# Transposing the normalised h in float32r, from raw copies made by SBUF-to-SBUF transfers

**Profile.** One profiled execution on the slowest core, in us unless ns is written; L12 is line 12 of the kernel. 1 busy time (PEld: TensorE's weight loads), 2 busy tenths in 40 slices (PEclk: granted clock), 3 DMA queues, 4 the chain that ended last, 5 costly groups with the idle time before them and its releaser, 6 DMA issues.

```text
span 788.0 us, 22463 instructions
## 1 busy us (share of the span) xinstructions
PE 758.0 (96%) x8127; PEld 633.2 (80%) x8127; DVE 652.4 (83%) x1934; ACT 365.7 (46%) x737; POOL 389.9 (49%) x703
## 2 busy tenths in 40 slices
PE   5699999999999999999999999999999999999994
PEld 4477888888888888888888888888888888888773
DVE  4379878899888889888888988888898888898772
ACT  2244445454454544445545454454544545444332
POOL 4245555545545454555645455555455465544431
PEclk9899999999999999999999999999999999999998
DMA  5000000000000000000000000000000000000000
GB/s 155 13 16 15 15 15 27 30 28 27 23 3 27 27 27 27 27 13 13 27 27 27 27 27 6 20 27 27 27 27 27 0 27 27 13 13 13 15 15 27
DMA packets 20889, 19.12 MB, mean 24 GB/s; under 512 B 2688, under 2 KB 20864, under 8 KB 20864
## 3 DMA queue, kind: packets, MB, share of 16 engines
q1 hardware_dynamic: 20864, 18.78, 7.6%
HBM read 10.39 MB, written 8.39 MB: 24 GB/s over the span
## 4 chain that ended last, share of the span: by engine, by line
PE 93%; DVE 3%; POOL 1%; issue 1%; ACT 1%; DMA 0%; SPq 0%; POOLq 0%; DVEq 0%; ACTq 0%
PE bank_K L312 15%; PE bank_R L312 14%; PE bank_V L312 14%; PE bank L312 7%; PE bank L432 6%; PE bank_T L323 6%; PE bank_KV L312 5%; PE bank_Q L312 5%; PE bank_KV L418 4%; PE bank L408 4%; PE bank_KV L445 2%; PE bank_Q L445 2%; PE bank_KV L450 2%; PE bank_Q L450 2%; PE bank L323 2%; PE bank_Q L394 2%
## 5 line engine op out<-in xcount | busy, mean ns | idle before, releaser
L312 PE MATMUL bank_K<-f_xk,wkT 128*128 128x256 f32 x512 | 126.5, 392 | 4.3 <-DVE f_xk L692 4.3
L312 PE MATMUL bank_R<-wrT,f_xr 128*128 128x256 f32 x512 | 123.2, 384 | 0.0
L312 PE MATMUL bank_V<-wvT,f_ka 128*128 128x256 f32 x512 | 121.3, 380 | 0.0
L935 POOL TENSOR_TENSOR x<-x,f_t 128x512 f32<-128x512 f32 x32 | 44.0, 1376 | 144.9 <-DVE f_t L704 144.9
L312 PEld LDWEIGHTS bank_K<-f_xk,wkT 128*128 128x128 f32 x512 | 97.9, 197 | 17.7 <-DVE f_xk L692 5.0
L312 PEld LDWEIGHTS bank_R<-wrT,f_xr 128*128 128x128 f32 x512 | 96.8, 194 | 15.1
L312 PEld LDWEIGHTS bank_V<-wvT,f_ka 128*128 128x128 f32 x512 | 94.9, 190 | 11.9
L692 DVE SCALAR_TENSOR_TENSOR f_xk<-f_d,muk,f_hT 128x256 f32<-128x256 f32 x128 | 85.1, 706 | 3.4
L692 DVE SCALAR_TENSOR_TENSOR f_xr<-f_d,mur,f_hT 128x256 f32<-128x256 f32 x128 | 84.8, 720 | 0.0
L522 ACT ACTIVATE f_hT<-bank_T 128x512 f32<-128x512 f32 x64 | 38.2, 597 | 85.7 <-PE bank_T L323 85.7
L941 POOL TENSOR_TENSOR h2b<-h,bo_rep 128x512 f32<-128x512 f32 x32 | 43.8, 1369 | 41.2 <-ACT h L502 41.2
(11 more groups left out here) (131 smaller groups left out, 1617.1 us busy)
## 6 DMA issues: line engine op xcount, KB each, us to landing
x_in<-in_L_attn_x_dram SPq DMA_DIRECT2D x32, 256.0 KB, 2.7
out_dram<-x SPq DMA_DIRECT2D x32, 256.0 KB, 2.2
wk_raw<-in_L_ffn_W_k_dram SPq DMA_DIRECT2D x1, 256.0 KB, 3.0
wr_raw<-in_L_ffn_W_r_dram SPq DMA_DIRECT2D x1, 256.0 KB, 3.9
wv_raw<-in_L_ffn_W_v_dram SPq DMA_DIRECT2D x1, 256.0 KB, 3.9
wq_raw<-in_L_attn_Wq_dram SPq DMA_DIRECT2D x1, 256.0 KB, 3.1
wo_p<-in_L_attn_Wo_dram SPq DMA_DIRECT2D x8, 32.0 KB, 3.8
bq_rep<-in_L_attn_bq_dram SPq DMA_DIRECT2D x1, 128.0 KB, 3.3
```

What stands on the lines that cost most here:

```text
L312: last = mm(out_of, lhs_of(ci), rhs_of(ci), start=ci == 0, stop=ci == CI - 1)
L935: g_.tensor_tensor(x3[:, q], x2[:, q], f2.t1[:], ALU.add).then_inc(f2.s["y"], 1)
```

**Timings so far.**

- median of 3 runs: 787.8 us (787.26 to 788.05)
- profiled execution: its time, its span: 789.75 us, 788.0 us
- TensorE matmuls busy: 758.0 us (96% of the span), 8127 instructions
- TensorE weight loads busy: 633.2 us (80%)
- VectorE busy: 652.4 us (83%)
- ScalarE busy: 365.7 us (46%)
- GpSimd busy: 389.9 us (49%)
- share of TensorE in the chain that ended last: 93%
- mean DMA rate: 24 GB/s

**Computes.**

```python
x = x + 0.5 * ffn(layernorm(x))
x = x + attn(layernorm(x))
x = x + 0.5 * ffn(layernorm(x))

def ffn(h):                       # token shift, then a gated square of a ReLU
    prev = shift_by_one_token(h)
    xr, xk = mu_r * h + (1 - mu_r) * prev, mu_k * h + (1 - mu_k) * prev
    return sigmoid(xr @ W_r.T) * (relu(xk @ W_k.T) ** 2 @ W_v.T)

def attn(h):                      # causal linear attention, 16 query heads, 4 key heads of 16
    q, k, v = h @ Wq + bq, (h @ Wk + bk) @ Wc @ We, (h @ Wv + bv) @ Wc @ We
    qf, kf = elu(q) + 1, elu(k) + 1
    o = (qf . cumsum(kf x v)) / (qf . cumsum(kf) + 1e-6)
    return layernorm(h + o @ Wo + bo) * gamma + beta
```

**Change tried.** The normalised h of each FFN and of the attention (`f1.h`, `f2.h`, `h2`) is copied, bits unchanged, by a transfer from SBUF to SBUF into a second tile of type float32r, and so is the identity matrix, once, ahead of the weight loads. SyncE issues these copies. TensorE transposes the float32r tiles against the float32r identity into the same PSUM bank, viewed as float32r. The transposes of the queries, keys and attention output, and all products, stay in float32. The order of the stages and their lags are new on every engine; the transposes of f1 now stand near the end of TensorE's body. Two waits on set-up work change places between the biases of k and v.

```diff
+F32R = mybir.dt.float32r
...
+        ident, ident_r = sb("ident", P, P), sb("ident_r", P, P, dt=F32R)
...
+            f.h, f.hr = sb(f"{n}_h", P, 2, D), sb(f"{n}_hr", P, 2, D, dt=F32R)
...
+        h2, h2r = sb("h2", P, 2, D), sb("h2r", P, 2, D, dt=F32R)
...
             load(0, 0)
+            sp_eng.wait_ge(consts, 1)
+            sp_eng.dma_start(ident_r[:].bitcast(F32), ident[:]).then_inc(ident_there, 16)
             for dst, src in ffn_loads:
...
+            def copy_h(k, q, s, dst, src, there):
+                sp_eng.wait_ge(s["h"], upto(k))
+                sp_eng.dma_start(dst[:].bitcast(F32), src[:]).then_inc(there, 16)
+
             def body(stage):
                 stage(load_next, 0)
-                stage(store, 7)
+                stage(copy_h, 1, f1.s, f1.hr, f1.h, f1.hr_there)
+                stage(copy_h, 4, f2.s, f2.hr, f2.h, f2.hr_there)
+                stage(store, 6)
+                stage(copy_h, 2, A, h2r, h2, h2r_there)
...
+            def raw_transposes(src, done):
+                for p in range(2):
+                    for ci in range(CI):
+                        last = tr(psT[:, ci, p, :].bitcast(F32R), src[:, p, ci * P:(ci + 1) * P], ident_r[:])
+                last.then_inc(done, 1)

             def ffn_T1(k, q):
-                pe.wait_ge(f1.s["h"], upto(k))
+                pe.wait_ge(f1.hr_there, 16 * upto(k))
                 bank_free(A["hT"], k - 2)
-                transposes(psT, f1.h, f1.s["hTp"])
+                raw_transposes(f1.hr, f1.s["hTp"])
...
# TensorE, the new order
             def body(stage):
+                stage(attend, 3, 1)
+                stage(attend, 3, 0)
+                stage(ffn_T2, 4)
+                stage(ffn_K, 1, f1, f2, -4)
+                stage(output_transpose, 3)
+                stage(ffn_V, 5, f2, f1, 3)
+                stage(attn_T, 2)
+                stage(output_product, 3)
+                stage(kvq_product, 2)
+                stage(ffn_R, 1, f1, f2, -4)
+                stage(ffn_K, 4, f2, f1, 3)
+                stage(v_spread, 2)
+                stage(k_transpose, 2)
+                stage(ffn_V, 1, f1, f2, -4)
+                stage(q_transpose, 2)
+                stage(state_growth, 2)
+                stage(scores, 2, 1)
+                stage(scores, 2, 0)
                 stage(ffn_T1, 0)
+                stage(ffn_R, 4, f2, f1, 3)
```

More of the change, by code:

```diff
@@ L47, in macaron_program, with sb @@
     with ctx:
-        def sb(name, *shape):
-            return ctx.enter_context(nc.sbuf_tensor(name, list(shape), F32))
+        def sb(name, *shape, dt=F32):
+            return ctx.enter_context(nc.sbuf_tensor(name, list(shape), dt))
         def sem(name):
@@ L71, in macaron_program @@
         mur, muk = sb("mur", P, CI), sb("muk", P, CI)
-        ident = sb("ident", P, P)
+        ident, ident_r = sb("ident", P, P), sb("ident_r", P, P, dt=F32R)
         causal = sb("causal", P, C)
@@ L91, in ffn_buffers @@
             f.negm, f.nmr = sb(f"{n}_negm", P, 2), sb(f"{n}_nmr", P, 2)
-            f.h = sb(f"{n}_h", P, 2, D)
+            f.h, f.hr = sb(f"{n}_h", P, 2, D), sb(f"{n}_hr", P, 2, D, dt=F32R)
+            f.hr_there = sem(f"{n}_hr_there")
             f.hT = sb(f"{n}_hT", P, CI, 2, P + 1)
@@ L113, in macaron_program @@
         a_veps, a_rstd, a_negm, a_nmr = (sb(f"a_{n}", P, 2) for n in ("veps", "rstd", "negm", "nmr"))
-        h2 = sb("h2", P, 2, D)
+        h2, h2r = sb("h2", P, 2, D), sb("h2r", P, 2, D, dt=F32R)
         h2b = sb("h2b", P, 2, 2, D)
@@ L158, in macaron_program @@
         consts = sem("consts")
+        ident_there, h2r_there = sem("ident_there"), sem("h2r_there")
         mask_step = sem("mask_step")
@@ L257, in store @@
                 sp_eng.dma_start(out_dram[k // NT, k % NT], x3[:, q]).then_inc(stored[q], 16)
+            def copy_h(k, q, s, dst, src, there):
+                sp_eng.wait_ge(s["h"], upto(k))
+                sp_eng.dma_start(dst[:].bitcast(F32), src[:]).then_inc(there, 16)
             def body(stage):
                 stage(load_next, 0)
-                stage(store, 7)
-            run(sp_eng, body, max_lag=7)
+                stage(copy_h, 1, f1.s, f1.hr, f1.h, f1.hr_there)
+                stage(copy_h, 4, f2.s, f2.hr, f2.h, f2.hr_there)
+                stage(store, 6)
+                stage(copy_h, 2, A, h2r, h2, h2r_there)
+            run(sp_eng, body, max_lag=6)
             for u in range(2):
@@ L273, in _ @@
             pe.wait_ge(consts, 1)
+            pe.wait_ge(ident_there, 16)
             pe.wait_ge(ffn_loaded, FFN_ALL)
@@ L324, in transposes @@
                 last.then_inc(done, 1)
+            def raw_transposes(src, done):
[3 more added lines that the diff above has]
+                last.then_inc(done, 1)
             def ffn_T1(k, q):
-                pe.wait_ge(f1.s["h"], upto(k))
+                pe.wait_ge(f1.hr_there, 16 * upto(k))
                 bank_free(A["hT"], k - 2)
-                transposes(psT, f1.h, f1.s["hTp"])
+                raw_transposes(f1.hr, f1.s["hTp"])
             def ffn_T2(k, q):
-                pe.wait_ge(f2.s["h"], upto(k))
+                pe.wait_ge(f2.hr_there, 16 * upto(k))
                 bank_free(f1.s["hT"], k + 3)
-                transposes(psT, f2.h, f2.s["hTp"])
+                raw_transposes(f2.hr, f2.s["hTp"])
             def ffn_K(k, q, f, other, other_k):
@@ L373, in attn_T @@
             def attn_T(k, q):
-                pe.wait_ge(A["h"], upto(k))
+                pe.wait_ge(h2r_there, 16 * upto(k))
                 bank_free(f2.s["hT"], k - 2)
-                transposes(psT, h2, A["hTp"])
+                raw_transposes(h2r, A["hTp"])
             def kvq_product(k, q):
@@ L468, in body @@
             def body(stage):
-                stage(ffn_T1, 0)
[L470 to L488, removed]
+                stage(attend, 3, 1)
[16 more added lines that the diff above has]
+                stage(scores, 2, 0)
+                stage(ffn_T1, 0)
+                stage(ffn_R, 4, f2, f1, 3)
             run(pe, body)
@@ L580, in body @@
             def body(stage):
-                stage(normalise_x, 0)
[L582 to L597, removed]
+                stage(exp_k, 3)
+                stage(exp_q, 3)
+                stage(k_relu, 5, f2)
+                stage(r_tanh, 2, f1)
+                stage(block_diagonal_k, 3)
+                stage(evacuate_q, 3)
+                stage(normalise_x2, 4)
+                stage(evacuate_hT, 1, f1)
+                stage(normalise_x1, 2)
+                stage(k_square, 5, f2)
+                stage(r_tanh, 5, f2)
+                stage(evacuate_hT, 4, f2)
+                stage(evacuate_output, 3)
+                stage(k_relu, 1, f1)
+                stage(evacuate_h2T, 2)
+                stage(k_square, 1, f1)
+                stage(normalise_x, 0)
             def masks_there():
@@ L707, in k_bias @@
             def k_bias(k, q):
-                if isinstance(k, int) and k == 0:
-                    attention_weights_scaled()
                 dve.wait_ge(A["kvqp"], upto(k))
@@ L715, in v_bias @@
             def v_bias(k, q):
+                if isinstance(k, int) and k == 0:
+                    attention_weights_scaled()
                 dve.wait_ge(A["kvqp"], upto(k))
@@ L819, in body @@
             def body(stage):
+                stage(x2_statistics, 4)
+                stage(mix, 5, f2, "xr", mur, "rp")
+                stage(gate, 2, f1)
+                stage(block_diagonal_v, 3)
+                stage(mask_state, 3)
+                stage(causal_mask, 3, 1)
+                stage(x1_statistics, 2)
+                stage(causal_mask, 3, 0)
+                stage(difference, 1, f1)
+                stage(mix, 1, f1, "xk", muk, "kp")
+                stage(normalise_output, 3, 1)
+                stage(normalise_output, 3, 0)
                 stage(difference, 4, f2)
+                stage(mix, 1, f1, "xr", mur, "rp")
+                stage(x_statistics, 0)
                 stage(mix, 4, f2, "xk", muk, "kp")
-                stage(x_statistics, 0)
                 stage(gate, 5, f2)
-                stage(mix, 1, f1, "xr", mur, "rp")
-                stage(mix, 4, f2, "xr", mur, "rp")
+                stage(attention_residual, 3)
+                stage(y_statistics, 3)
+                stage(centre_y, 3)
+                stage(v_bias, 2)
                 stage(k_bias, 2)
-                stage(v_bias, 2)
                 stage(q_bias, 2)
-                stage(attention_residual, 3)
                 stage(k_feature, 2)
-                stage(y_statistics, 3)
+                stage(x2_sum, 3)
                 stage(q_feature, 2)
[L833 to L845, removed]
             run(dve, body)
@@ L965, in body @@
             def body(stage):
+                stage(states, 3)
+                stage(x1_factors, 2)
                 stage(h2_and_bo, 2)
+                stage(x_factors, 0)
+                stage(x3_sum, 5)
                 stage(x1_and_beta, 3)
```

(4 more changed lines are left out.)

**Estimate beforehand.** TensorE, busy for all 280.00 us of the steady stretch, was taken to set the time. From 787.8 us, 21 us saved by faster transposes and 6 us added in fill and drain gave 773 us, range 761 to 789 us.

**Outcome.** The kernel now needs 0.85% more time.

The kernel became slower: 795.3 us (791.74 to 796.12, 9 runs) against 787.62 us of the kernel before (786.51 to 793.08, 9 runs). The ratio is 1.0085, with a 95% interval of 1.0062 to 1.0108. The traced execution has a span of 793.5 us, 5.5 us more than before.

What follows compares the result with a forecast made beforehand.

Steps and rivals of the forecast that it cites:

- float32r lets a column pass in half the time: TensorE's three transpose groups per step: each falls to some 0.28 us, saving 0.66 us a step, 21 us in 32 steps.
- fill and drain cost about 6 us: Fill and drain: about two copies between normalising and transposing, 6 us with the identity's copy.
- The identity's copy ahead of the weight loads: Start of the kernel: this copy is counted within the 6 us added for fill and drain.
- no copy is waited for in the steady state: Steady loop: three 256 KB copies a step, on idle queues with room from the new lags, cause no wait.
- VectorE could lose its place: Steady stretch, 120 to 400 us: work added to engines other than TensorE costs nothing unless VectorE, 88% busy, loses its place.
- The rival named: Transposes: float32r passes 128 columns no faster, nothing pays for fill and drain, about 794 us; chance of slower 0.18.
- The order: Loop stages: the new lags give each copy room, so no wait is expected in the steady state; no separate size given.

**Why the prediction was wrong.**

The forecast was 773 us, from 787.8 us less 21 us in the loop and plus 6 us in fill and drain. The measured 795.3 us lies beyond its range and on the other side of no change.

**The main cause.** The loop gained only some 6 us, and the copies cost about 14 us outside it, in the fill at the start and the drain at the end. The largest part of these 14 us is the place of the first copy: SyncE issued it behind all weight loads, at 15.18 us, though its source was ready at 7.19 us, and TensorE waited for it for 7.58 us. With that copy alone issued ahead of the last 13 loads, the kernel took 789.3 us, a ratio to the kernel before of 1.0010 instead of 1.0085, which is 5.9 us (some 3.6 to 8.2 us by the intervals of the two ratios) of the 7.7 us that were lost.

**That float32r lets a column pass in half the time, so that a group of four transposes falls to 0.28 us and a step by 0.66 us: this step failed, and is the larger error.** With the new order alone, float32 transposes and no copies, a step took 23.16 us, exactly that of the kernel before; with float32r in the same order it took 22.97 us. The gain is 0.19 us a step, 6 us in all instead of 21. A group fell to 0.36 to 0.37 us, which saves some 0.13 us and not 0.22, and then the float32 product behind it took 0.07 us longer. The forecast had halved nearly the whole group, 0.50 to 0.28 us, and no row gave that half; but a transpose is also a load of 128 columns of weights. The records of the transposes of the FFNs, by tile (min, median and longest, ns), first with the new order alone, then with the whole change:

```profile
L330 PEld LDWEIGHTS bank_T<-ident,f_h x256: 137/140/230, 9.9 to 770.1; 128*128 128x128 f32 x128
L330 PE MATMUL bank_T<-ident,f_h x256: 272/273/475, 10.1 to 770.2; 128*128 128x128 f32 x128
```

```profile
L342 PEld LDWEIGHTS bank_T<-ident_r,f_hr x256: 137/138/183, 18.0 to 778.3; 128*128 128x128 f32 x128
L342 PE MATMUL bank_T<-ident_r,f_hr x256: 242/250/370, 18.0 to 778.4; 128*128 128x128 f32 x128
```

The weight load is 138 ns instead of 140 ns, and only the matmul's record shrinks, by 23 ns, 8% and not half. Whether the weight load that stayed as it was is what holds a group at 0.36 us, no run shows. In the Trainium skill, "TensorE: Matmul & The Clock Gate", the section on weight-path perf modes gives the fast weight load as "no win fp32"; the float32r loads of this trace show no gain either, 138 ns against 140 ns.

**That fill and drain cost about 6 us: this term was mis-sized.** It was taken as the landing time of about two copies and the identity's. A copy did land as fast as supposed, in 2.3 us, against 2.7 us for a load from memory. What was left out is where SyncE's program puts it: a queue that issues in order at about half a microsecond a transfer, with 13 loads ahead that TensorE's first transposes of h do not need. The cost measures 795.3 - 787.6 + 6.1 = 13.8 us. Of these, 5.9 us are the first copy's place. The other 7.9 us are seen in part: between the traced executions of the new order alone and of the change with its first copy early, the first attention products start at 45.08 us and 47.95 us, 2.9 us later, and the drain is 2.6 us longer, with a wait of 0.80 us for the last copy and a product of 3.74 us behind it that takes 1.89 us at the full clock. The remaining 2.4 us are not settled; runs of one and the same of these kernels differ by up to 7 us.

**The identity's copy ahead of the weight loads** was rightly held to be small: TensorE's first transposes, of the weights, started at 7.65 us instead of 7.29 us, and at 7.54 us with the new order alone, which has no such copy.

**That no copy is waited for in the steady state** held. All waits for copies in the trace, 13.3 us, are in the first 82 us and the drain; TensorE is busy for all 280.00 us between 120 and 400 us. That VectorE could lose its place did not happen either: its share there fell from 88% to 80%, and to 79% with the new order alone.

**The rival named**, that float32r is no faster at all and that 6 us of fill and drain take the time to 794 us, came near the measured time for another reason: float32r is faster by a little, and the ends cost more than twice the 6 us.

**The order**, on which the forecast only leant for the room that it gives the copies, is not the cause. Alone it took 788.3 us against 788.49 us, ratio 0.9999 (0.9978 to 1.0021). Without it, with copies and float32r in the old order, the kernel took 804.26 us, ratio 1.0203, with 28.5 us of waits that a copy ended instead of 13.3; some of both are time in which h itself was not ready.

**What to carry to other kernels.**

Before a transfer is put on the path of a pipeline, look at the program of the engine that issues it, and at its first use above all: the landing time of 2.3 us was hidden in every steady step, while the place behind 13 loads that could wait cost 5.9 us once. When a datatype is to speed up a short matmul, split its time into weight load, moving pass and what the next product then takes first; here the datatype shortened only the matmul's part, by some 0.13 us a group, and the product behind it gave 0.07 us, about half, back. A change that adds latency needs an order with room for it, but judge the order alone too: here it was worth nothing without the copies and 9 us with them (804.3 to 795.3 us).

**What the runs showed of the hardware that was not expected.**

The clock adds to what a wait costs. After its waits of 7.58, 4.38 and 2.54 us in the fill, TensorE ran eight passes of a product in 3.78 us from 36.62 us on, at a granted clock of 0.50 (1.2 of 2.4 GHz), where they take 1.89 us at the full clock, and it was back at the full clock by 49.02 us. The mean clocks of 0.86 in the first 20 us and 0.73 in the next 40 make, by an estimate, 27 us at half speed, where 1.00 and 0.91 make 7 us in the kernel before and 1.00 and 0.87 make 10 us with the first copy early. From that product to the first attention products the whole change took 57.04 - 36.62 = 20.4 us, and with the first copy early 47.95 - 30.64 = 17.3 us, for the same operations.

VectorE's mixing of a token with its neighbour was much slower in the kernel before than in any kernel with the new order, because GpSimd worked beside it there. The timeline of the kernel before, VectorE and GpSimd:

```profile
414.09 1.91 DVE L692 SCALAR_TENSOR_TENSOR f_xk<-f_d,muk,f_hT 128x256 f32<-128x256 f32 x2
414.30 1.41 POOL L941 TENSOR_TENSOR h2b<-h,bo_rep 128x512 f32<-128x512 f32 x1 [1.25 <-ACT h L502]
...
418.79 0.88 DVE L692 SCALAR_TENSOR_TENSOR f_xk<-f_d,muk,f_hT 128x256 f32<-128x256 f32 x2
```

The same two operations took 1.91 us beside an addition of GpSimd and 0.88 us alone. Of the 256 such operations in the trace, 59 took over 1 us in the kernel before, all of them begun while an operation of GpSimd ran, and one in that with the whole change; the means of the two kinds fell from 706 and 720 ns to 474 and 480 ns. They make 58 of the 59.5 us by which VectorE's busy time fell, from 652.4 to 592.9 us. It is the order that did this, and it bought no time: the new order alone has means of 475 and 481 ns and ran as long as the kernel before, and copies and float32r in the old order left 706 and 720 ns. In the Trainium skill, "SBUF — State Buffer", the section "SBUF: two separate sides" calls the port pair that the two engines share "an exclusive lock, not a bandwidth split"; the rows agree in the main: the second of the two mixes began at 414.50 us, while the addition ran, took 1.51 us, and ended at 416.00 us, 0.28 us behind the addition's end at 415.72 us.
